# Two cross-attention stages: stores issued ahead of older loads, weighing one slot later, and inverse roots from ScalarE's logarithm and exponential

### What is the reference?

```python
def _layernorm(x, axis=-1, eps=1e-05):
    m = jnp.mean(x, axis=axis, keepdims=True)
    v = jnp.var(x, axis=axis, keepdims=True)
    return (x - m) / jnp.sqrt(v + eps)
...
    x = x + _L0_xattn_ref(_layernorm(x, axis=-1), ctx_1024, ctx_1024, mask_1x1xSxS2_fk1, ...)
    x = x + _L0_attn_ref(_layernorm(x, axis=-1), ...)
    x = x + _L0_ffn_ref(_layernorm(x, axis=-1), ...)
    x = x + _L1_xattn_ref(_layernorm(x, axis=-1), ctx_1024, ...)
    x = x + _L1_attn_ref(_layernorm(x, axis=-1))
    x = x + _L1_ffn_ref(_layernorm(x, axis=-1), ...)
...
# in _L1_xattn_ref (16 heads of 16 channels), for queries and keys:
    def rms_norm(x, w):
        var = jnp.mean(x * x, axis=-1, keepdims=True)
        return x * jax.lax.rsqrt(var + EPS) * w
...
    attn = jnp.einsum('bhtd,bhsd->bhts', q, k) * scale
    attn = jax.nn.softmax(attn, axis=-1)
    out = jnp.einsum('bhts,bhsd->bhtd', attn, v)
```

### What was edited?

- SyncE's slot j first waits for `flip` of j and stores j, and then loads j-1. `bounce` has four buffers in place of two.
- TensorE weighs three slots back in place of two, and the merge, the join, the output projection and the addition to x move with it (`OUT_SLOT` from 3 to 0 of the group after next).
- The key and query roots: ScalarE computes exp(-0.5 ln(v + eps)), VectorE adds one Newton step of three instructions. The twelve-step root stays for the 32 last keys alone. The keys' sums move ahead of the flips in VectorE's slot.
- The layer norms use the same two activations and a Newton step. ScalarE's tables are loaded by explicit instructions, one set holding logarithm and exponential.
- Two pairs of semaphores (`lastvalues`, `qw`) are shared by both stages with adjusted counts (left out below).

```diff
...
@@ -300,12 +308,12 @@
         EARLY = 3
-        WEIGH_AHEAD, MERGE_AHEAD, LATE = -2, -3, 2
+        WEIGH_AHEAD, MERGE_AHEAD, LATE = -3, -4, 2
         stored = [sem(f"bounce_stored{p}") for p in range(2)]
         regrouped = [sem(f"regrouped{p}") for p in range(2)]
-        bounce = [nc.dram_tensor(f"bounce{i}", [P, 4 * KW2 * 4 * T], F32, kind="Internal").ap() for i in range(2)]
-
-        OUT_SLOT = 3
+        bounce = [nc.dram_tensor(f"bounce{i}", [P, 4 * KW2 * 4 * T], F32, kind="Internal").ap() for i in range(QB)]
+
+        OUT_SLOT = 0
         def ahead(n, k, j, it, by):
@@ -515,6 +523,9 @@
             def regroup(l, n, k, j, it):
                 q = xs[l]
+                if there(n) and not late(n, j):
+                    sp.wait_ge(q["flip"], 2 * batch(n, j) + 2)
+                    sp.dma_start(bounce[j], halves[j % 2].rearrange("p a w i q -> p (a w i q)")).then_inc(stored[j % 2], 16)
                 n1, _, j1, _ = ahead(n, k, j, it, -1)
                 if there(n1) and not late(n1, j1):
@@ -522,13 +533,7 @@
                     for a in range(4):
                         sp.dma_start(probT[p][T * a:T * a + T].rearrange("k g w i q -> k g (w i q)"),
-                                     bounce[p].rearrange("(g k) (a x) -> a k g x", k=T, a=4)[a]).then_inc(regrouped[p], 16)
-                if late(n, j):
-                    return
-                p = j % 2
-                sp.wait_ge(q["flip"], 2 * batch(n, j) + 2)
-                after(sp, regrouped[p], 64 * pairs(l, n, j))
-                sp.dma_start(bounce[p], halves[p].rearrange("p a w i q -> p (a w i q)")).then_inc(stored[p], 16)
+                                     bounce[j1].rearrange("(g k) (a x) -> a k g x", k=T, a=4)[a]).then_inc(regrouped[p], 16)
             def expert_traffic(l):
...
@@ -750,8 +755,8 @@
                     pe.wait_ge(q["recip"], b + 1)
                     after(pe, q["outc"], b)
-                    if j == OUT_SLOT:
-                        after(pe, q["xa"], n)
+                    if j == OUT_SLOT and not (isinstance(n, int) and n < 2):
+                        pe.wait_ge(q["xa"], n - 1)
                     if late(n1, j1):
                         pe.wait_ge(both_xs["turnc"], KW2 * (LATE * l + b - (QB * NT - LATE)) + KW2)
@@ -771,9 +776,9 @@
                 def project(n, k, j):
-                    if not there(n) or j != OUT_SLOT or (isinstance(n, int) and n == 0):
-                        return
-                    output(n - 1, 1)
+                    if j != OUT_SLOT or (isinstance(n, int) and n < 2):
+                        return
+                    output(n - 2, 1)
                 def output(n, merged):
...
@@ -838,6 +843,7 @@
                     pe.wait_ge(q["lastkeys"], 7)
                     slots(pe, slot, -1)
+                project(NT, 0, 0)
                 for j in range(-WEIGH_AHEAD):
                     weigh(NT, 0, j, None)
@@ -1160,11 +1166,18 @@
             copy = ACT.Copy
             A = nc.scalar.activation
+            def inv_root(dst, logs, src, eps, sem_name, count):
+
+                A(logs, src, ACT.Ln, bias=eps[:, 0:1]).then_inc(sem_name, 1)
+                act.wait_ge(sem_name, count)
+                A(dst, logs, ACT.Exp, scale=-0.5).then_inc(sem_name, 1)
+
             def ln_root(s):
                 if s == 0:
+                    nc.scalar.preload_act_table_set("natural_log_exp_and_others")
                     act.wait_ge(blank, 1)
                 act.wait_ge(ln_var, s + 1)
-                A(ln_sd[:, :], ln_ve[:, :], ACT.Sqrt).then_inc(ln_std, 1)
+                inv_root(ln_ys[:, :], ln_lv[:, :], ln_mv[:, :, 1], epsilon, ln_std, 2 * s + 1)
             def ln_copy(s):
                 for b in range(4):
...
@@ -1234,6 +1247,20 @@
                     A(ktb[j2 % 2][:, :, 0:LASTKEY].rearrange("p c (w r) -> p w c r", w=KW2),
                       bank[7].rearrange("p (w c r) -> p w c r", w=KW2, c=KC), copy).then_inc(q["tc"], 1)
+
+                def key_roots(n, k, j, it):
+
+                    n2, k2, j2, pair = ahead(n, k, j, it, SUMS_AHEAD)
+                    if not there(n2) or j2 < QB - 1:
+                        return
+                    act.wait_ge(q["ss"], batch(n2, j2) + 1)
+                    inv_root(root_k[:, :], root_l[:, 0:QB * KW2 * NH], kss.rearrange("p t h -> p (t h)"),
+                             keps, q["root"], KEY_STEPS * n2 + 1)
+
+                def query_roots(half):
+
+                    act.wait_ge(q["qss"], half + 1)
+                    inv_root(root_q[:, :], root_v[:, 0:4 * NH], qss[:, 0:4 * NH], keps, q["qroot"], 2 * half + 1)
                 def turned_queries(n, j):
@@ -1290,6 +1317,8 @@
                     if l == 1:
                         squares(n, k, j, it)
+                        if isinstance(n, int) and n == 0 and j == 2:
+                            query_roots(1)
                         turned_queries(n, j)
                         turned_keys(n, k, j, it)
@@ -1298,6 +1327,8 @@
                     exps(n, k, j, it, 1)
                     if l == 1:
+                        if not (isinstance(n, int) and n < 0):
+                            key_roots(n, k, j, it)
                         keys(n, k, j, it)
                     shared(n, k, j, it)
...
@@ -1318,11 +1349,13 @@
                     slots(act, slot, -KEYS_AHEAD[l], 1 - EARLY)
                 else:
+                    key_roots(-1, 1, 0, None)
                     qsq = outT.rearrange("p c n -> p (c n)").rearrange("p (t d) -> p t d", t=NT)
                     for t in range(NT):
-                        act.wait_ge(q["qw"], t + 1)
+                        act.wait_ge(both_xs["qw"], 4 + t + 1)
                         A(qsq[:, t, :], bank[4 + t % 2][:, 0:D], ACT.Square)
                         A(xn[:, t, :], bank[4 + t % 2][:, 0:D], copy).then_inc(q["qc"], 1)
+                    query_roots(0)
                     act.wait_ge(q["lastkeys"], 6)
                     A(klast[:, :, :], bank[5][:, 0:KC * B].rearrange("p (c b) -> p c b", c=KC), copy).then_inc(q["lastkeys"], 1)
...
@@ -1512,10 +1546,12 @@
                 for t in range(NT):
                     ins = V.bn_aggr(ln_mv[:, t, :], ln_stats[:, t, :])
-                mine(ins)
-                V.tensor_scalar(ln_ve[:, :], ln_mv[:, :, 1], 1e-5, None, ALU.add).then_inc(ln_var, 1)
-                dve.wait_ge(ln_std, s + 1)
-                mine(V.reciprocal(ln_rs[:, :], ln_sd[:, :]))
+                ins.then_inc(ln_var, 1)
+                dve.wait_ge(ln_var, s + 1)
+                dve.wait_ge(ln_std, 2 * s + 2)
+                mine(V.scalar_tensor_tensor(ln_hv[:, :], ln_mv[:, :, 1], 1e-5, ln_ys[:, :], ALU.add, ALU.mult))
+                mine(V.scalar_tensor_tensor(ln_hv[:, :], ln_hv[:, :], -0.5, ln_ys[:, :], ALU.mult, ALU.mult))
+                mine(V.scalar_tensor_tensor(ln_rs[:, :], ln_hv[:, :], 1.5, ln_ys[:, :], ALU.add, ALU.mult))
                 for t in range(NT):
                     to, of = xn[:, t, :], x[:, t, :]
@@ -1631,22 +1667,31 @@
                     dve.wait_ge(q["sq"], b2 + 1)
                     if j2 == 0:
-                        after(dve, q["root"], ROOT_STEPS * n2)
+                        after(dve, q["root"], KEY_STEPS * n2)
                     V.tensor_reduce(kss[:, KW2 * j2:KW2 * j2 + KW2, :].rearrange("p w h -> p (w h)"),
                                     ksq[j2 % 2].rearrange("p w (h d) -> p (w h) d", d=HD), AX_X, ALU.add).then_inc(q["ss"], 1)
-                    if j2 < QB - 1:
-                        return
-                    dve.wait_ge(q["ss"], b2 + 1)
-
+
+                def refine(dst, src, y, t, eps, step):
+
+                    step(V.scalar_tensor_tensor(t, src, eps, y, ALU.add, ALU.mult))
+                    step(V.scalar_tensor_tensor(t, t, -0.5, y, ALU.mult, ALU.mult))
+                    step(V.scalar_tensor_tensor(dst, t, 1.5, y, ALU.add, ALU.mult))
+
+                def refine_keys(n, k, j, it):
+
+                    n2, k2, j2, pair = ahead(n, k, j, it, SUMS_AHEAD)
+                    if not there(n2) or j2 < QB - 1:
+                        return
+                    dve.wait_ge(q["root"], KEY_STEPS * n2 + 2)
                     after(dve, q["kn"], QB * n2)
-                    step = iter(range(1, ROOT_STEPS + 1))
+                    step = iter(range(3, KEY_STEPS + 1))
                     def rooted(ins):
                         ins.then_inc(q["root"], 1)
-                        dve.wait_ge(q["root"], ROOT_STEPS * n2 + next(step))
+                        dve.wait_ge(q["root"], KEY_STEPS * n2 + next(step))
                     flat = lambda v: v.rearrange("p t h -> p (t h)")
-                    inv_root(flat(kr), flat(kss), QB * KW2 * NH, rooted)
+                    refine(flat(kr), flat(kss), root_k[:, :], root_m[:, :], 1e-6 * HD, rooted)
                 def norm(n, k, j, it):
@@ -1688,9 +1733,10 @@
                     if step == 1:
                         dve.wait_ge(q["qc"], 4 * half + 4)
```

(50 more changed lines are left out.)

### What did one profiled run look like?

One profiled execution on the slowest core, in us unless ns is written; L12 is line 12 of the kernel. 1 busy time (PEld: TensorE's weight loads), 2 busy tenths in 40 slices (PEclk: granted clock), 3 DMA queues, 4 the chain that ended last, 5 costly groups with the idle time before them and its releaser, 6 DMA issues.

```text
span 1060.0 us, 23728 instructions
## 1 busy us (share of the span) xinstructions
PE 884.5 (83%) x8334; PEld 715.0 (67%) x8334; DVE 596.4 (56%) x1832; ACT 422.1 (40%) x1189; POOL 335.7 (32%) x388
## 2 busy tenths in 40 slices
PE   5897989878897599999986669888977674999993
PEld 3665666654586599999965546655655454999992
DVE  3765766652374731111158798888985576633334
ACT  2754655633333123323325456565555452010110
POOL 1421122000110421111143577777773350511111
PEclk9999999997998799999988779999989686999997
DMA  8566667573000589889551145556444000899984
GB/s 244 184 206 194 201 210 221 165 230 109 1 1 1 220 341 374 320 331 331 208 169 40 65 136 180 180 181 198 142 161 155 2 2 0 301 388 331 333 310 134
DMA packets 98981, 198.77 MB, mean 188 GB/s; under 512 B 21512, under 2 KB 71952, under 8 KB 90064
## 3 DMA queue, kind: packets, MB, share of 16 engines
q1 hardware_dynamic: 92160, 175.83, 49.4%
q10 hardware_dynamic: 2992, 11.58, 3.2%
q0 software_dynamic: 3744, 10.26, 2.5%
HBM read 148.80 MB, written 48.84 MB: 186 GB/s over the span
## 4 chain that ended last, share of the span: by engine, by line
PE 43%; DVE 21%; DMA 15%; SPq 7%; issue 7%; ACT 5%; POOL 1%; DVEq 1%; POOLq 0%; ACTq 0%
PE lower L1099 16%; DMA bounce<-turned_probs 12%; PE upper L1109 11%; SPq L524 5%; PE upper L1072 3%; ACT arena L1268 2%; PE upper L873 2%; DVE turned_probs L1573 2%; DVE arena L1554 2%; DVE x L2024 1%; SPq L497 1%; PE lower L612 1%; PE upper L1058 1%; DVE root_t L1674 1%; PE upper L897 1%
## 5 line engine op out<-in xcount | busy, mean ns | idle before, releaser
L1099 PEld LDWEIGHTS lower<-arena 128*128 128x128 f32 x1472 | 171.2, 192 | 6.5 <-issue 2.3
L1099 PE MATMUL lower<-arena 128*128 128x128 f32 x1472 | 172.2, 275 | 3.3 <-issue 1.8
L698 PE MATMUL upper<-wkv,arena 128*128 128x256 f32 x512 | 133.6, 406 | 0.2 <-ACT arena L1254 0.2
L1109 PE MATMUL upper<-arena 128*128 128x256 f32 x552 | 126.4, 379 | 0.0
L2200 POOL DMA_INDIRECT ytok<-arena,dest x46 | 44.2, 961 | 244.2 <-DVE arena L1975 222.6
L698 PEld LDWEIGHTS upper<-wkv,arena 128*128 128x128 f32 x512 | 97.0, 199 | 24.7 <-issue 11.8
L1109 PEld LDWEIGHTS upper<-arena 128*128 128x128 f32 x552 | 101.5, 190 | 12.0
L1467 ACT ACTIVATE arena<-lower,arena 128x128 f32<-128x128 f32 x184 | 52.6, 368 | 127.8 <-PE lower L1099 127.8
L1573 DVE STREAM_TRANSPOSE turned_probs<-arena 128x512 f32<-128x512 f32 x120 | 81.0, 694 | 2.1 <-ACT arena L1268 2.0
L2096 POOL TENSOR_TENSOR arena<-arena 128x512 f32<-128x512 f32 x64 | 67.6, 1069 | 45.1 <-DMA arena<-in_ctxT_dram 43.1
L1268 ACT ACTIVATE arena<-lower,arena 128x257 f32<-128x257 f32 x128 | 59.1, 476 | 52.2 <-DVE arena L1554 52.1
(11 more groups left out here) (255 smaller groups left out, 1580.4 us busy)
## 6 DMA issues: line engine op xcount, KB each, us to landing
arena<-in_ew_dram SPq DMA_DIRECT2D x69, 1024.0 KB, 6.9
bounce<-turned_probs SPq DMA_DIRECT2D x60, 512.0 KB, 3.6
arena<-bounce SPq DMA_DIRECT2D x240, 128.0 KB, 3.0
arena<-in_ew_dram SPq DMA_DIRECT2D x23, 512.0 KB, 8.4
arena<-in_ctxT_dram ACTq DMA_DIRECT2D x11, 1028.0 KB, 7.4
xslot<-zero SPq DMA_DIRECT2D x2, 2967.0 KB, 18.1
arena<-xslot SPq DMA_DIRECT2D x46, 129.0 KB, 4.4
arena<-in_ctxT_dram SPq DMA_DIRECT2D x5, 1028.0 KB, 7.5
```

The source lines that it names most:

```text
L698: ins = mm(bank[4][:, w * D:w * D + D], dctx[k2][:, c, j2, w * P:w * P + P], wkv[l][:, c, D:2 * D], start=(c == 0), stop=(c == KC - 1))
L1099: ins = mm(bank[1 + half][:, i * P:i * P + P], ew[k][:, at:at + P], exT[k % 2][:, c, :], start=(c == 0), stop=(c == KC - 1))
L1109: ins = mm(bank[4 + k % 2][:, 0:D], eh[k % 2][:, i, :], ew[k][:, at:at + D], start=(i == 0), stop=(i == nh - 1))
```

### What were the times without the change?

| | before |
|---|---|
| median of 3 runs (lowest to highest) | 1059.11 us (1056.49 to 1061.67) |
| profiled execution, its own time | 1061.86 us |
| its span in the profile | 1060.0 us |
| mean granted TensorE clock | 0.922 |
| busy: TensorE / VectorE / ScalarE / GpSimd | 884.5 / 596.4 / 422.1 / 335.7 us |

### Did it help?

Faster: a run takes 3.9% less time than it did.

| | before | after |
|---|---|---|
| median (lowest to highest) | 1059.82 us (1056.49 to 1061.67, 4 runs) | 1018.99 us (1014.34 to 1021.11, 4 runs) |
| ratio of the times, 95% interval | 1 | 0.961, 0.957 to 0.965 |
| profiled execution, its span | 1060.0 us | 1012.4 us |
| mean granted TensorE clock | 0.922 | 0.934 |
| busy: TensorE / VectorE / ScalarE / GpSimd | 884.5 / 596.4 / 422.1 / 335.7 us | 871.0 / 562.0 / 415.2 / 338.0 us |

The kernel is 40.8 us faster by the medians. The two profiled executions differ by 47.6 us, since the profiled one of the changed kernel (1014.34 us) was the fastest of its four and that of the kernel before (1061.86 us) was slower than its median.

A forecast was written before the change was run, and what follows sets the result against it. The prediction took the store-landing chain, then TensorE, to bound the first cross stage, and VectorE, then TensorE, the second. Its terms 13 + 20 + 10 + 6 sum to 49 us saved, giving 1010 us, range 990 to 1032.

The forecast's parts named there:

- The first stage was forecast to lose 13 us: First cross-attention stage: store-landing chain gone, TensorE fills from 0.90 to about 0.97 busy, cutting 180 us by about 13.
- a risk for the stages' ends: Both cross stages: later weighing lengthens both ends by a few us, within a case of about 1,067 us; slower 0.04.
- The second stage was forecast to lose 20 us: Second cross-attention stage: TensorE goes from 0.86 to about 0.95 busy and stops the gain; 200 us lose about 20.
- at least 22 us leaving VectorE: Second stage's roots on VectorE: four old lines cost 31.0 us, the three remaining steps 8.6, so at least 22 leave.
- The ends were forecast to lose 5.4 us each: End of each cross stage: last store no longer queues behind a round trip, 5.4 us each, 10 together.
- Two roots ahead of the second stage's first scores: Before the second stage's first scores: two roots in series lose nine steps of about 0.36 us each, 6 us.
- The layer norms at about zero: Layer norms' roots: a further activation and two vector steps against dropped table loads, put at zero.

### Why was the prediction right in the main, and which terms were off?

The 40.8 us (1059.82 to 1018.99 us, ratio 0.961) have two main causes, one in each cross-attention stage. In the first, each store into DRAM waited for the landing of the one before; with the old store order and the old weighing put back, the kernel took 1039.8 us (0.975 of the time before, 0.970 to 0.980), and the first stage was about as long as before. In the second, VectorE's twelve-step roots held the pace; with those put back, and with them the old place of the keys' sums, it took 1041.96 us (0.980, 0.976 to 0.983), and the second stage's batches were 19.5 us longer. By these ratios the store order with the later weighing is worth about 1.4% of the time and the roots about 1.8%, each known to about half a per cent. The remaining 0.7% is not shown to belong to either, and the layer norms' new roots were not tried alone.

That the forecast sum of 49 us lies near the 47.6 us between the two traces is in part luck: the batches of the two stages gave 8.3 us more than forecast, the ends and the stretch between the stages 9.4 us less.

- **The first stage was forecast to lose 13 us, as TensorE would fill from 0.90 to 0.97.** The mechanism was right and the size too small: from first to last scores it went from 191.4 to 173.8 us, 17.6 less. TensorE reached only 0.955, from a mean of 0.890, and by that rise alone 191.4 us would have become an estimated 178.4. The rest is busy time of TensorE itself, an estimated 170 us before (0.890 of 191.4) and 166 after. The granted clock may hold part of this, as it was 0.94 from 90 to 120 us before and 1.00 after; no run shows how much. Short of 0.97, TensorE still waited for six loads, 8.2 us in all from 32 to 205 us, where there had been 16 such waits and 17.4 us. The six slow loads in the chain of waits each start within 1.8 us behind the issue of one of ScalarE's six loads of the context. Three of those were issued at 64.07, 86.88 and 110.28 us, and the loads of the probabilities behind them started at 64.86, 87.90 and 111.03 us and took 7.3 to 7.8 us, against a median of 3.7 in the stage. Behind 172 us, with the last context load over, TensorE waited for none. That the two kinds of transfer hold each other up is read from these times and was not tested.
- **The later weighing had no price or role of its own in the prediction.** It named the later use of the loads together with the store order as the cure, and counted the lateness by itself only as a risk for the stages' ends. The runs show that neither does it alone. With the stores ahead but the weighing two slots back the kernel took 1092.4 us, 2.6% more than before although it had the new roots; with the weighing three back but the old order 1047.7 us, no better than with both undone (1039.8 us). Issuing the store first puts the older loads behind the next batch's flip, so a ring of waits closes from weighing to scores to flip to load to weighing. With a slow load it was 17.9 us long over two slots, 8.9 us each. In the changed kernel it was 17.3 us (from the weighing at 78.47 us to that at 95.75) over three slots, 5.8 us each, close to the mean of 5.6 us a slot (173.8 / 31).
- **The second stage was forecast to lose 20 us, with at least 22 us leaving VectorE and TensorE stopping the gain at 0.95.** The stage's batches lost 23.7 us. That the 22 us nearly came true is luck, by two errors that cancel. The old root's nine groups of steps were 44.5 us of VectorE from 590 to 810 us, where four groups with 31.0 us had been counted. And for the same eight roots (seven of the keys, one of the queries) the three steps that stay cost 20.4 us (5.2 + 7.7 + 4.5 for the keys and 3.0 for the queries), not 8.6. So 24.1 us left, and 4.1 us came as new waits for ScalarE's logarithm and exponential. TensorE ended at 0.90, with VectorE at 0.86 and GpSimd at 0.87: no one engine stopped the gain.
- **The ends were forecast to lose 5.4 us each, 10 together; this term failed.** From last scores to last addition the first stage took 16.9 us after 16.0, the second 16.2 after 19.7: 2.6 us in all. With the old order and weighing put back they took 16.2 and 17.5 us. At the first stage's end the weighing no longer waits for its loads, but a slot of lateness leaves five weighings in place of four behind the last scores. And the output projection of the group before, which had run there while TensorE waited for a load (at 224.91 us), now stands in the chain of waits between two weighings:

```profile
206.95 0.58 PE upper L769 x32
...
208.56 1.12 PE upper L788 x4
...
209.70 0.43 DVE x L1652
...
210.38 0.65 PE upper L769 x32
```

- **Two roots ahead of the second stage's first scores were forecast to lose 6 us.** Between the stages 4.0 us went, of which 1.9 from the layer norm's first output to the first scores (27.7 to 25.8 us). The first keys' root became a wait of 1.6 us behind ScalarE's layer-norm copies and then 1.7 us of work, 3.3 in place of 3.7. The queries' root saved 2.5 us, and 1.1 of that went again, as the multiplication behind it took 2.30 us beside GpSimd's work in place of 1.23.
- **The layer norms at about zero** held: from the first stage's last addition to the next layer norm's first output it was 7.7 us before (235.3 to 243.0) and 7.2 after (218.8 to 226.0). ScalarE's table loads fell from 14 to 4, of 1283 ns each, and a further activation and one more step of VectorE (three for two; the prediction had counted two more) stand against them. The Trainium skill's page "ScalarE: Activation LUTs", section "Table sets: the hidden batching unit", has logarithm and exponential in one set, so that both need one load; the trace agrees, as in the two cross stages no load is left, where there had been one in each (at 31.0 and 595.6 us).

About 7 of the 47.6 us of the traces are not in the medians, and no single stage is shown to hold them.

### What carries over to other kernels?

A ring of waits allows no less time per slot than its length divided by the number of slots over which it closes. Moving a store ahead of older loads takes one edge out of a ring and puts another in, so follow the new ring before trusting it: here the order alone made the kernel 2.6% slower than before, and with one more slot of lateness it paid. Where a chain of small steps is thinned, count all the groups that go, and price those that stay from the stretch in which they will run, not from the mean of steps that mostly ran with GpSimd idle.

### What did the runs show of the hardware that was not expected?

A small VectorE step took up to 4.5 times as long beside GpSimd's work as with GpSimd idle (1.31 us against 0.29). Timelines of both engines around one root of the second stage (start us, us, engine line operation), the kernel before:

```profile
724.57 1.09 DVE L1672 TENSOR_SCALAR root_y<-root_y 128x128 int32<-128x128 int32 x1
725.69 0.60 DVE L1674 SCALAR_TENSOR_TENSOR root_t<-root_v,root_y 128x128 f32<-128x128 f32 x1
726.33 0.29 DVE L1675 TENSOR_TENSOR root_t<-root_t,root_y 128x128 f32<-128x128 f32 x1
...
725.53 0.61 POOL L2102 TENSOR_TENSOR arena<-qT,const 128x256 f32<-128x256 f32 x1
```

The changed kernel:

```profile
663.48 1.31 DVE L1676 SCALAR_TENSOR_TENSOR root_m<-arena,root_k 128x128 f32<-128x128 f32 x1 [0.45 <-ACT root_k L1173]
664.83 1.15 DVE L1677 SCALAR_TENSOR_TENSOR root_m<-root_m,root_k 128x128 f32<-128x128 f32 x1
...
663.38 1.27 POOL L2115 TENSOR_TENSOR arena<-arena 128x512 f32<-128x512 f32 x1
```

Before, the first two of the rows took 1.09 and 0.60 us while GpSimd was working, and the steps from 726.33 us on 0.29 us each, just after GpSimd's last instruction had ended at 726.14: the twelve-step chain outlasted GpSimd. The three-step chain lies beside GpSimd's work for most of its length; its first two steps took 1.31 and 1.15 us, and the first of them ended at 664.79, just behind GpSimd's instruction (664.65). With GpSimd idle, for the stage's first keys (from 552.11 us), the same three steps took 0.29 us each. This would account for the 20.4 us that the three-step chains cost, where the prediction had put 8.6 from a mean of mostly undisturbed steps. No run separated the two engines; this is read from the timelines alone. The Trainium skill's page "SBUF — State Buffer", section "Who interferes with whom", says that a VectorE instruction with two SBUF inputs contends with a GpSimd instruction that reads SBUF, while a reduction on trn2 never does; the traces agree, as the sums' reduction took 0.68 us both beside GpSimd's work (at 661.68) and with GpSimd idle (at 549.05).

TensorE's mean granted clock was 0.92 of full speed in the second stage's middle before (610 to 790 us), with TensorE 0.84 busy, and 0.98 after (600 to 750 us), with TensorE 0.90 busy. Before, it stood at 0.50, the lower of its two levels (1.2 of 2.4 GHz), from 612 to 616 us, behind four us in which TensorE had been busy for 1.29 us, and at 0.52 from 632 to 636 us, behind four with 1.18. That fewer such pauses raised it is read from these rows; no run shows it by itself.
